# Values hi beside lo as stationary, softmax weights hi beside lo as moving operand, in two of four attention layers

## The chip, the cores and the metric

The kernel runs on the eight cores of one Trainium2 chip. Each core computes one element of the batch of eight and exchanges nothing with the others. The metric is the time of one execution on the device in microseconds (us), that of the slowest core. Five engines share a core's work: TensorE (PE: matmuls; PEld: its weight loads), VectorE (DVE), ScalarE (ACT), GpSimd (POOL) and SyncE (SP), which here only starts the loads.

## What is computed

Four cross-attention layers follow each other on x (112 x 256) with one context (375 x 512). Layers 0, 1 and 3 have 16 heads of 64:

```python
q = hidden_states @ Wq; k = encoder_hidden_states @ Wk; v = encoder_hidden_states @ Wv   # 16 heads of 64
logits = einsum('bhqd,bhkd->bhqk', q, k) * scale + col_bias
probs = softmax(logits, axis=-1)
out = einsum('bhqk,bhkd->bhqd', probs, v)
out = out.reshape(B, HW, HEADS * HEAD_DIM) @ Wo + bo + residual
```

Layer 2 normalises x by its root mean square and has 16 query heads of 16 over 4 key and value heads. All inputs are float32.

## The kernel before

A float32 value is split into a high part (`hi`, rounded to the type fp32r) and the rest (`lo`), and a product is made of three fast passes, hi·hi, hi·lo and lo·hi, that add up in one PSUM bank (`three`, L350 to L358). ACT writes a `hi` as a copy out of PSUM, DVE the `lo` as bank minus hi (L669), POOL the `lo` of weights.

**Units and pairs.** Heads are taken in pairs, eight pairs (`PAIRS`) a layer, n from 0 to 31. The context's keys and values are made in 12 units of four heads (four units for each big layer): two steps `keys` (PE 2.07 us each) and three steps `values` (1.43 us each). They do not depend on x, so they serve as filling between the steps of any layer.

**The steps of a pair.** `scores(n)` (L443) makes both heads' logits in banks 0 and 1. DVE takes their maximum (`maximum`, L719), ACT the exponential with the row sums (`exp`, L590), and the rows are divided by the sums: DVE makes the reciprocal and the multiplication (`normalise`, L731), except that in layers 1 and 2 POOL multiplies the second head (`POOL_NORM`). `transpose(n)` (L472) turns the weights into banks 2 and 3, ACT copies them as `pT_hi` (L594), DVE subtracts for `pT_lo` (L742). `attend(n)` (L486) makes weights times values in bank 6 (`ps_pv`), [128, 224]: stationary are the values of both heads, 128 columns; moving are both heads' weights, 224 columns; three passes over three chunks of 125 keys, nine matmuls. Half of the result is of use: rows 0 to 63 with columns 0 to 111 for the first head, rows 64 to 127 with columns 112 to 223 for the second. ACT copies the first to `oT`, DVE the second (`attended`, L600 and L747), both at once. `output(w)` (L513) multiplies `oT` by a slice of Wo and adds up in bank 7. In layer 2 the keys and values hold hi and lo side by side already.

**Order.** A table `FILL` says for each step of each layer how many filling steps follow it; `order()` makes one list `ORDER` from it, and every engine walks this list in order. ACT and DVE take the exponential and the normalisation of a pair one step after its scores. `LAGS` says how many pairs `transpose` and `attend` lag behind `scores`: (1, 0) in layer 0, (1, 1) later. So between two scores stand one transpose, one attend, one output and the filling. DVE also has a step of the next layers' bias (`token_bias`) behind each of the first 14 attends. `attend(n+1)` waits until bank 6 is read, `output(n)` until `oT` is written.

**Loads.** All are issued by SP. The first 256 columns of layer 0's Wq come with x, the rest (L328) behind the context and the first values' weights.

Of the kernel before, what the change touches and what calls it, by code (L numbers as in the profile page):

```python
# [22 lines left out]
F32R = mybir.dt.float32r  # L23
# [53 lines left out]
def writes_by(layer):  # L77
# [10 lines left out]
)  # L88

QUERY_SLOTS = ((-1, -1, 1), (-1, 0, 0), (-1,), (-1, 0, 0))  # L90

OUT_LATE = (0, 1, 1, 1)

POOL_NORM = (0, 1, 1, 0)
# [4 lines left out]
def pool_heads(n):  # L99

    return sum(POOL_NORM[i // PAIRS] for i in range(n))

# [53 lines left out]
NUMBER = {piece: m for m, piece in enumerate(PIECES)}  # L156

# [26 lines left out]
def program(nc, io, out):  # L184
    with ExitStack() as ctx:
# [3 lines left out]
        def split(name, shape):  # L189
# [15 lines left out]
        v = split("v", [TK, RING, TCH, QW])  # L205
# [3 lines left out]
        pT = split("pT", [TK, 2, TCH, 2, S])  # L209
# [42 lines left out]
            act_ctx act_wk act_wv act_wk2 act_p act_exp act_t act_o act_root  # L252
            dve_ctx dve_p dve_wv dve_max dve_inv dve_norm dve_t dve_o dve_acc dve_step dve_table dve_ms dve_xn
# [14 lines left out]
        def output_rows(n, e):  # L268

            if n // PAIRS != 2:  # L270
                return slice(e * HD, (e + 1) * HD)
            g = 2 * (n % 2) + e
            return slice(g * GROUP_ROWS, (g + 1) * GROUP_ROWS)

# [74 lines left out]
        def _(pe):  # L349
# [122 lines left out]
            def transpose(n):  # L472
                for e in range(2):

                    if e == 1 and POOL_NORM[n // PAIRS]:
                        pe.wait_ge(sems["pool_norm"], pool_heads(n + 1))
                    else:
                        pe.wait_ge(sems["dve_norm"], 2 * n - pool_heads(n) + e + 1)

                    if n:  # L480
                        pe.wait_ge(sems["dve_t"], 2 * (n - 1) + e + 1)
                    for t in range(TCH):
                        last = nc.tensor.transpose(ps_t[e][0:TK, t * S:(t + 1) * S], probs[:, n % HELD, e, t * TK:(t + 1) * TK], ident[0:S, 0:S])  # L483
                    last.then_inc(sems["pe_t"], 1)

            def attend(n):  # L486
                pe.wait_ge(sems["dve_t"], 2 * n + 2)

                if n:
                    pe.wait_ge(sems["act_o"], n)  # L490
                    pe.wait_ge(sems["dve_o"], n)

                def weights(b, t):
                    return pT[b][:, n % 2, t].rearrange("p e s -> p (e s)")
                dst = ps_pv[:, 0:2 * S]
                if n // PAIRS == 2:

                    for t in range(TCH):
                        for b in (HI, LO):
                            last = nc.tensor.matmul(dst, v2[:, t].rearrange("p g d -> p (g d)"), weights(b, t),  # L500
                                                    start=(t == 0 and b == HI), stop=(t == TCH - 1 and b == LO))
                else:
                    u, p = unit_of(n), n % 2
                    pe.wait_ge(sems["dve_p"], NUMBER[("values", u, TCH - 1)] + 1)
                    last = three(dst, lambda a, t: v[a][:, u % RING, t, p * P:(p + 1) * P], weights, TCH)
                last.then_inc(sems["pe_pv"], 1)

            def output(w):
                n = OUTPUT_PAIRS[w]
                layer, i = n // PAIRS, n % PAIRS  # L510
                pe.wait_ge(sems["act_o"], n + 1)
                pe.wait_ge(sems["dve_o"], n + 1)
                first = w == 0 or OUTPUT_PAIRS[w - 1] // PAIRS != layer  # L513
# [33 lines left out]
        def _(act):  # L547
# [17 lines left out]
            def piece(m):  # L565
# [9 lines left out]
                elif kind == "values":  # L575
                    u, t = which
                    last = copy(v[HI][:, u % RING, t, :], src[0:TK, 0:QW])
# [16 lines left out]

            def probs_hi(n):
# [3 lines left out]
                for e in range(2):  # L599
                    act.wait_ge(sems["pe_t"], 2 * n + e + 1)  # L600
                    copy(pT[HI][:, n % 2, :, e, :], chunks(ps_t[e][0:TK], TCH, S)).then_inc(sems["act_t"], 1)
# [15 lines left out]
            for step in ORDER:  # L617
# [3 lines left out]
                elif kind == "attend":  # L621
                    attended(step[1])
# [29 lines left out]
                if scored is not None:  # L652
                    exp(scored)
                    scored = None
# [4 lines left out]
        def _(dve):  # L659
# [34 lines left out]
            def piece(m):  # L694
# [11 lines left out]
                elif kind == "values":  # L706
                    u, t = which
                    last = low(v[LO][:, u % RING, t, :], src[0:TK, 0:QW], v[HI][:, u % RING, t, :])
# [22 lines left out]
            def normalise(n):  # L731
                for e in range(2):
# [3 lines left out]
                    if e == 0 or not POOL_NORM[n // PAIRS]:  # L736
# [4 lines left out]
            def probs_lo(n):  # L741
                for e in range(2):  # L742
                    dve.wait_ge(sems["act_t"], 2 * n + e + 1)
                    low(pT[LO][:, n % 2, :, e, :], chunks(ps_t[e][0:TK], TCH, S), pT[HI][:, n % 2, :, e, :]).then_inc(sems["dve_t"], 1)

            def attended(n):
                dve.wait_ge(sems["pe_pv"], n + 1)  # L747
# [3 lines left out]
                rows = output_rows(n, 1)  # L751
                nc.vector.tensor_copy(oT[rows, w % 2, :], heads_columns(ps_pv[rows], 1)).then_inc(sems["dve_o"], 1)
# [83 lines left out]
        def _(pool):  # L836
# [26 lines left out]
            def scale_probs(n):  # L863

                pool.wait_ge(sems["dve_inv"], 2 * n + 2)
                nc.gpsimd.tensor_tensor(probs[:, n % HELD, 1, :], probs[:, n % HELD, 1, :], row_inv[:, n % HELD, 1:2].to_broadcast([S, T]),  # L866
                                        ALU.mult).then_inc(sems["pool_norm"], 1)
# [6 lines left out]
            for step in ORDER:  # L874
# [24 lines left out]
                if step[0] == "scores" and POOL_NORM[step[1] // PAIRS]:  # L899
# [59 lines left out]
```

## Time and profile before

| | |
|---|---|
| three timed runs | 229.76, 248.29 and 248.88 us, median 248.29 |
| profiled execution | 229.34 us |
| its spans, core by core | 225.1 to 227.1 us |
| granted TensorE clock | 0.998 to 1.000 |
| busy share of the span | PE 96%, weight loads 86%, DVE 69%, ACT 57%, POOL 37% |
| loads | done for the most part by 110 us |

The profiled execution's span is 227.1 us on its slowest core; 2.2 us lie around it. Spans and stretches below are in us from the span's start. A matmul's own duration (some 280 ns) is longer than the distance between two matmuls (some 110 ns), since they overlap; the distance is what a matmul costs.

### The profile page before, as it was taken

Reading aid. Unit: us, or ns where it says so; the run is one execution under the profiler, and the core shown is the slowest. Engines: PE = TensorE matmul, PEld = TensorE weight load, DVE = VectorE, ACT = ScalarE, POOL = GpSimd, SP = SyncE. Lnnn points to the kernel's source line nnn. Section 1 sums busy time; section 2 is a strip of 40 time slices with the busy share of each in tenths; the row PEclk is TensorE's granted clock in tenths of the full one; section 3 lists DMA queues with packets and bytes.
Section 4 is the critical chain, followed back from the end, with each engine's and each line's share of the span. In section 5 each row is a group of like instructions: output and inputs, shape, how many; then the busy total and the mean of one; then the engine's idle time right before and its main releaser. Section 6 shows DMA issues by size and latency. Waiting matters only on the chain.

```text
span 226.7 us, 4428 instructions; the slowest of 8 cores (225.1 to 227.1 us)
## 1 busy us (share of the span) xinstructions
PE 218.4 (96%) x1538; PEld 194.2 (86%) x1538; DVE 157.0 (69%) x460; ACT 128.3 (57%) x336; POOL 83.6 (37%) x117
## 2 busy tenths in 40 slices
PE   5899999999999999999999999999999899999994
PEld 5568999899899998899988898888888799888792
DVE  0637588974799435758668865598898259778981
ACT  2344577763766324479557456379676327546660
POOL 1016556844356131149957250027772600000000
PEclk9999999999999999999999999999999999999999
DMA  5999999963201971002523303000000000000000
GB/s 101 253 319 318 265 252 308 325 231 97 93 18 74 253 228 77 4 0 95 186 93 95 93 0 93 4 0 3 0 0 1 3 0 4 0 0 3 0 0 20
DMA packets 8292, 22.16 MB, mean 98 GB/s; under 512 B 880, under 2 KB 3808, under 8 KB 7888
## 3 DMA queue, kind: packets, MB, share of 16 engines
q1 hardware_dynamic: 8272, 21.90, 32.1%
q8 instruction: 12, 0.20, 0.3%
q14 instruction: 8, 0.07, 0.1%
HBM read 21.78 MB, written 0.11 MB: 97 GB/s over the span
## 4 chain that ended last, share of the span: by engine, by line
PE 88%; DVE 4%; DMA 2%; issue 2%; ACT 2%; POOL 1%; SPq 1%; DVEq 0%; ACTq 0%
PE bank L357 52%; PE bank L483 10%; PE bank L468 7%; PE bank L525 5%; PE bank L407 4%; PE bank L365 4%; DMA first<-in_ctxT_wk 2%; PE bank L500 2%; PE bank L461 1%; DVE pT_lo L669 1%; PE bank L432 1%; PE bank L379 1%; POOL probs L866 1%; ACT pT_hi L549 1%; ACT probs L592 1%
## 5 line engine op out<-in xcount | busy, mean ns | idle before, releaser
L845 POOL TENSOR_TENSOR wv_lo<-wv_raw,wv_hi 128x256 fp32r<-128x256 f32 (+1 forms) x46 | 34.3, 776 | 32.0 <-ACT wv_hi L549 32.0
L357 PE MATMUL bank<-wv_hi,ctxT_hi 128*125 128x256 f32 (+1 forms) x140 | 42.0, 300 | 0.1
L845 POOL TENSOR_TENSOR wk_lo<-wk_raw,wk_hi 128x256 fp32r<-128x256 f32 (+1 forms) x45 | 33.6, 777 | 22.2 <-ACT wk_hi L549 22.1
L357 PE MATMUL bank<-wv_lo,ctxT_hi 128*125 128x256 f32 (+1 forms) x140 | 39.6, 283 | 0.0
L357 PE MATMUL bank<-wv_hi,ctxT_lo 128*125 128x256 f32 (+1 forms) x140 | 39.6, 283 | 0.0
L592 ACT ACTIVATE probs<-probs,neg_max 112x375 f32<-112x375 f32 x64 | 38.2, 605 | 0.0
L549 ACT ACTIVATE pT_hi<-bank 125x336 fp32r<-125x336 f32 x64 | 25.5, 446 | 16.3 <-PE bank L483 16.3
L357 PE MATMUL bank<-ctxT_hi,wk_hi 128*128 128x376 f32 x92 | 32.7, 355 | 0.0
L669 DVE TENSOR_TENSOR pT_lo<-bank,pT_hi 125x336 fp32r<-125x336 f32 x64 | 29.6, 501 | 3.7 <-ACT pT_hi L549 3.5
L357 PE MATMUL bank<-ctxT_lo,wk_hi 128*128 128x376 f32 x92 | 30.8, 335 | 0.0
L357 PE MATMUL bank<-ctxT_hi,wk_lo 128*128 128x376 f32 x92 | 30.7, 333 | 0.0
L483 PEld LDWEIGHTS bank<-ident,probs 112*125 112x125 f32 x192 | 24.2, 188 | 7.4 <-issue 5.1
L483 PE MATMUL bank<-ident,probs 112*125 112x112 f32 x192 | 29.2, 285 | 0.9 <-POOL probs L866 0.8
L866 POOL TENSOR_TENSOR probs<-probs,row_inv 112x375 f32<-112x375 f32 x16 | 13.0, 811 | 42.0 <-DVE row_inv L734 42.0
L357 PEld LDWEIGHTS bank<-wv_hi,ctxT_hi 128*125 128x125 f32 x140 | 26.0, 186 | 2.2 <-issue 1.8
L669 DVE TENSOR_TENSOR kT_lo<-bank,kT_hi 128x376 fp32r<-128x376 f32 x24 | 13.0, 547 | 20.1 <-ACT kT_hi L549 19.9
L738 DVE TENSOR_SCALAR probs<-probs,row_inv 112x375 f32<-112x375 f32 x48 | 25.7, 535 | 1.7
L357 PEld LDWEIGHTS bank<-wv_lo,ctxT_hi 128*125 128x125 f32 x140 | 26.1, 186 | 0.1
L549 ACT ACTIVATE v_hi<-bank 125x256 fp32r<-125x256 f32 x36 | 13.7, 381 | 21.8 <-PE bank L357 20.3
L357 PEld LDWEIGHTS bank<-wv_hi,ctxT_lo 128*125 128x125 f32 x140 | 26.0, 186 | 0.0
L549 ACT ACTIVATE kT_hi<-bank 128x376 fp32r<-128x376 f32 x24 | 11.6, 483 | 24.9 <-PE bank L357 24.8
L669 DVE TENSOR_TENSOR v_lo<-bank,v_hi 125x256 fp32r<-125x256 f32 x36 | 15.1, 422 | 14.1 <-ACT v_hi L549 11.8
(97 smaller groups left out, 448.2 us busy)
## 6 DMA issues: line engine op xcount, KB each, us to landing
wv_raw<-in_wv SPq DMA_DIRECT2D x11, 512.0 KB, 4.5
wk_raw<-in_wk SPq DMA_DIRECT2D x11, 512.0 KB, 6.2
wo<-in_wo SPq DMA_DIRECT2D x3, 1024.0 KB, 13.6
x_wq<-in_wq SPq DMA_DIRECT2D x2, 1024.0 KB, 10.2
first<-in_ctxT_wk SPq DMA_DIRECT2D x4, 316.0 KB, 6.9
x_wq<-in_wq SPq DMA_DIRECT2D x1, 768.0 KB, 12.2
wv_raw<-in_wv_wide SPq DMA_DIRECT2D x1, 640.0 KB, 5.6
rows_in<-in_rows SPq DMA_DIRECT2D x1, 560.0 KB, 18.0
```

The costliest lines, as they stand in the source:

```text
L357: last = nc.tensor.matmul(dst, lhs(a, c), rhs(b, c), start=(i == 0), stop=(i == total - 1))
L365: last = nc.tensor.matmul(piece_bank(NUMBER[("keys", 0, p)])[:, 0:TP], wk_first[:, c, p * P:(p + 1) * P], ctx_raw[:, c, :], start=(c == 0) ...
L407: last = nc.tensor.matmul(dst[:, p * S:(p + 1) * S], wq[:, i % 2, c, first:first + P], x[:, c, :], start=(c == 0), stop=(c == CC - 1))
L468: last = nc.tensor.matmul(ps_s[e][0:S, 0:TP], qT[a][half(e), u % QUARTERS, p, :], kT[b][half(e), u % RING, p, :], start=(a == b), stop=(a ...
L483: last = nc.tensor.transpose(ps_t[e][0:TK, t * S:(t + 1) * S], probs[:, n % HELD, e, t * TK:(t + 1) * TK], ident[0:S, 0:S])
L525: nc.tensor.matmul(ps_o[0:S, 0:C], oT[:, w % 2, :], weights, start=first, stop=(i == PAIRS - 1)).then_inc(sems["pe_wo"], 1)
L549: return nc.scalar.activation(dst, src, ACT.Copy, scale=scale)
L592: nc.scalar.activation(probs[:, n % HELD, e, :], probs[:, n % HELD, e, :], ACT.Exp, bias=neg_max[:, n % HELD, e:e + 1], scale=-1.0, accum_ ...
L669: return nc.vector.tensor_tensor(dst, src, hi.bitcast(F32), ALU.subtract)
L738: nc.vector.tensor_scalar(probs[:, n % HELD, e, :], probs[:, n % HELD, e, :], row_inv[:, n % HELD, e:e + 1], None, ALU.mult).then_inc(sems ...
L845: return nc.gpsimd.tensor_tensor(dst, raw, hi.bitcast(F32), ALU.subtract)
L866: nc.gpsimd.tensor_tensor(probs[:, n % HELD, 1, :], probs[:, n % HELD, 1, :], row_inv[:, n % HELD, 1:2].to_broadcast([S, T]), ALU.mult).th ...
```

## The change

In layers 0 and 1 (`ATTEND` = "dve") the values of one head are stored as 64 columns of hi beside 64 columns of lo, and its transposed weights as 112 columns of hi beside 112 of lo. One matmul with 128 stationary and 224 moving columns then makes all four products hi·hi, hi·lo, lo·hi and lo·lo of one head, in four quarters of the bank. Three chunks for each of two heads make six matmuls for a pair. The products must be summed: DVE adds the two halves of rows 0 to 63 for both heads with one `tensor_reduce` of 448 elements, and then, for each head, adds the first 112 columns of rows 64 to 127; rows 64 to 127 of the other 112 columns (lo·lo) are left out. ACT no longer copies `oT` in these layers. Layers 2 and 3 keep their scheme; their operands lie in the new tensors. In layer 0 the first head's multiplication by the reciprocal goes from DVE to ACT (`NORM`). `FILL` and `QUERY_SLOTS` are changed, so the filling stands elsewhere, and at the start a `queries` step moves ahead of the first `values`.

```diff
-    {"queries": "4100", "scores": "30000000", "transpose": "12122210", "attend": "00000001", "output": "01100011", "turn": "1"},
+    {"queries": "2120", "scores": "20000000", "transpose": "12111211", "attend": "10011010", "output": "01010011", "turn": "1"},
...
-POOL_NORM = (0, 1, 1, 0)
+NORM = (("act","dve"),("dve","pool"),("dve","pool"),("dve","dve"))
+
+ATTEND = ("dve","dve","plain","plain")
...
-        v = split("v", [TK, RING, TCH, QW])
+        v = sb("v", [TK, RING, TCH, 2 * QW], F32R)
...
-        pT = split("pT", [TK, 2, TCH, 2, S])
+        pT = sb("pT", [TK, 2, TCH, 2, 2, S], F32R)
+        summed = sb("summed", [HD, 2, 2, S])
...
                 if n:
-                    pe.wait_ge(sems["act_o"], n)
                     pe.wait_ge(sems["dve_o"], n)
+                    if attended_by(n, "plain"):
+                        pe.wait_ge(sems["act_o"], attended_by(n, "plain"))
...
-                    last = three(dst, lambda a, t: v[a][:, u % RING, t, p * P:(p + 1) * P], weights, TCH)
+                    if ATTEND[n // PAIRS] == "plain":
+                        last = three(both, lambda a, t: v[:, u % RING, t, a * QW + p * P:a * QW + (p + 1) * P], lambda b, t: pT[:, n % 2, t, :, b, :], TCH)
+                    else:
+
+                        for e in range(2):
+                            for t in range(TCH):
+                                last = nc.tensor.matmul(ps_pv[:, products(e)], v[:, u % RING, t, (2 * p + e) * P:(2 * p + e + 1) * P],
+                                                        pT[:, n % 2, t, e].rearrange("p part s -> p (part s)"), start=(t == 0), stop=(t == TCH - 1))
...
+            def scale_probs(n):
+                for e in range(2):
+                    if NORM[n // PAIRS][e] == "act":
+                        act.wait_ge(sems["dve_inv"], 2 * n + e + 1)
+                        copy(probs[:, n % HELD, e, :], probs[:, n % HELD, e, :], row_inv[:, n % HELD, e:e + 1]).then_inc(sems["act_norm"], 1)
...
+                nc.vector.tensor_reduce(summed[:, n % 2], ps_pv[0:HD, 0:4 * S].rearrange("p (e part s) -> p e s part", e=2, part=2),
+                                        op=ALU.add, axis=AX.X).then_inc(sems["dve_sum"], 1)
+                dve.wait_ge(sems["dve_sum"], attended_by(n + 1, "dve"))
+                for e in range(2):
+                    last = nc.vector.tensor_tensor(oT[half(e), w % 2, :], ps_pv[HD:P, products(e, 1)], summed[:, n % 2, e], ALU.add)
+                last.then_inc(sems["dve_o"], 1)
```

Where the work stands on the engines is shown at three places (a name is the tile that a row writes, behind the arrow what it reads; `bank` is PSUM). First DVE, layer 0, behind the third pair's weights; before:

```order
L669 TENSOR_TENSOR pT_lo<-bank,pT_hi 125x3x112 [waits act_t] x2
L734 RECIPROCAL row_inv<-row_sum 112x1 [waits act_exp]
L738 TENSOR_SCALAR probs<-probs,row_inv 112x375 [waits dve_inv]
L734 RECIPROCAL row_inv<-row_sum 112x1 [waits act_exp]
L738 TENSOR_SCALAR probs<-probs,row_inv 112x375 [waits dve_inv]
L669 TENSOR_TENSOR kT_lo<-bank,kT_hi 128x376 [waits act_p]
L752 COPY oT<-bank 64x112 [waits pe_wo,pe_pv]
L683 SCALAR_TENSOR_TENSOR chosen<-col,tok,chosen 112x375
```

and now:

```order
L703 TENSOR_TENSOR pT<-bank,pT 125x3x112 [waits act_t] x2
L768 RECIPROCAL row_inv<-row_sum 112x1 [waits act_exp] x2
L772 TENSOR_SCALAR probs<-probs,row_inv 112x375 [waits dve_inv]
L703 TENSOR_TENSOR kT_lo<-bank,kT_hi 128x376 [waits act_p]
L791 TENSOR_REDUCE summed<-bank 64x224 [waits pe_wo,pe_pv]
L795 TENSOR_TENSOR oT<-bank,summed 64x112 [waits dve_sum]
L795 TENSOR_TENSOR oT<-bank,summed 64x112
L717 SCALAR_TENSOR_TENSOR chosen<-col,tok,chosen 112x375
```

One multiplication has gone from DVE, and three instructions stand where one copy stood. Second PE, the end of layer 1 (the last pair's attend, the last two outputs, and `keys2`); before:

```order
L525 MATMUL bank<-wo,oT 112x256 [waits dve_o,act_o]
L357 MATMUL bank<-pT_hi,v_hi 128x224 [waits dve_o,dve_p,act_o,dve_t]
L357 MATMUL bank<-pT_lo,v_hi 128x224
L357 MATMUL bank<-pT_hi,v_lo 128x224
...
L525 MATMUL bank<-wo,oT 112x256 [waits dve_o,act_o] x2
L357 MATMUL bank<-ctxT_hi,wk_hi 128x376 [waits pool_wk2,dve_p]
```

and now:

```order
L551 MATMUL bank<-wo,oT 112x256 [waits dve_o]
L529 MATMUL bank<-pT,v 128x224 [waits dve_p,dve_o,dve_t]
L529 MATMUL bank<-pT,v 128x224 x5
L551 MATMUL bank<-wo,oT 112x256 [waits dve_o] x2
L379 MATMUL bank<-ctxT_hi,wk_hi 128x376 [waits pool_wk2,dve_p]
```

Nine matmuls have become six, and the second of the two outputs stands behind the attend with one output between, as before. Third PE at the start, behind the first keys; before:

```order
L365 MATMUL bank<-first 128x376 [waits dma_ctx3]
L365 MATMUL bank<-first 128x376
L379 MATMUL bank<-wv_raw,first 125x256 [waits dma_wv0]
L379 MATMUL bank<-wv_raw,first 125x256 x3
L357 MATMUL bank<-wv_hi,ctxT_hi 125x256 [waits dve_ctx,dve_wv,pool_wv,dve_p]
```

and now:

```order
L387 MATMUL bank<-first 128x376 [waits dma_ctx3]
L387 MATMUL bank<-first 128x376
L429 MATMUL bank<-x_wq 128x112 [waits dma_wq0]
L429 MATMUL bank<-x_wq 128x112 x3
L401 MATMUL bank<-wv_raw,first 125x256 [waits dma_wv0,dve_p]
L401 MATMUL bank<-wv_raw,first 125x256 x3
L429 MATMUL bank<-x_wq 128x112 [waits dve_p]
```

The second group of queries has moved ahead of the first values, and the third group ahead of the second values.

## Rows read from the trace of the kernel before

**Rows 1.** The page: instructions by engine, and PE over 40 slices of the span.

```profile
PE 218.4 (96%) x1538; PEld 194.2 (86%) x1538; DVE 157.0 (69%) x460; ACT 128.3 (57%) x336; POOL 83.6 (37%) x117
...
PE   5899999999999999999999999999999899999994
```

**Rows 2.** Stretches: length, busy us of PE, PEld, DVE, ACT, POOL, then clock.

```profile
24.00:56.00 32.00, 32.00 (x238) 29.70 (x236) 24.32 (x68) 20.45 (x51) 18.85 (x27) 1.00 0.78 251
56.00:80.00 24.00, 23.97 (x180) 22.26 (x177) 18.73 (x49) 14.24 (x36) 11.19 (x15) 1.00 0.33 109
83.90:111.00 27.10, 27.10 (x195) 24.96 (x194) 17.41 (x54) 16.32 (x43) 12.78 (x17) 1.00 0.15 56
111.00:138.00 27.00, 26.97 (x200) 24.52 (x199) 20.52 (x56) 16.26 (x43) 14.55 (x21) 1.00 0.26 90
165.00:179.00 14.00, 12.67 (x92) 10.54 (x91) 10.63 (x37) 9.55 (x28) 6.83 (x10) 1.00 0.01 2
189.00:205.00 16.00, 16.00 (x122) 14.16 (x121) 12.95 (x43) 8.64 (x27) 0.00 (x0) 1.00 0.01 2
```

**Rows 3.** Timeline of PE, pair 5's attend: first and last of nine, then output.

```profile
60.39 0.27 PE L357 MATMUL bank<-pT_hi,v_hi 125*128 125x224 f32 x1
...
61.28 0.27 PE L357 MATMUL bank<-pT_hi,v_lo 125*128 125x224 f32 x1
61.38 0.59 PE L525 MATMUL bank<-wo,oT 128*112 128x256 f32 x2
```

**Rows 4.** Groups by form on DVE: count, busy us, mean ns.

```profile
L738 DVE TENSOR_SCALAR probs<-probs,row_inv 112x375 f32<-112x375 f32 x48 | 26.3, 548 | 1.7
L669 DVE TENSOR_TENSOR v_lo<-bank,v_hi 125x256 fp32r<-125x256 f32 x36 | 15.1, 421 | 14.1 <-ACT v_hi L549 11.9 <-ACT v L549 2.0
L669 DVE TENSOR_TENSOR kT_lo<-bank,kT_hi 128x376 fp32r<-128x376 f32 x24 | 13.1, 547 | 20.6 <-ACT kT_hi L549 20.4
L752 DVE COPY oT<-bank 64x112 f32<-64x112 f32 x24 | 6.7, 278 | 3.0 <-PE bank L357 2.3
L774 DVE TENSOR_REDUCE is_low<-ident 128x1 f32<-128x64 f32 x1 | 0.2, 220 | 0.6 <-POOL ident L839 0.6
```

**Rows 5.** The same view of ACT.

```profile
L549 ACT ACTIVATE kT_hi<-bank 128x376 fp32r<-128x376 f32 x24 | 11.6, 483 | 25.9 <-PE bank L357 24.8 <-PE bank L365 1.0
L549 ACT ACTIVATE oT<-bank 64x112 f32<-64x112 f32 x24 | 6.1, 255 | 11.2 <-PE bank L357 11.1
```

**Rows 6.** Timeline, layer 0, one pair: bias step, transposes, pT_lo.

```profile
61.89 1.36 DVE L687 SCALAR_TENSOR_TENSOR chosen<-chosen 112x375 f32<-112x375 f32 x1
...
62.61 0.91 PE L483 MATMUL bank<-ident,probs 112*125 112x112 f32 x6
...
64.23 0.92 DVE L669 TENSOR_TENSOR pT_lo<-bank,pT_hi 125x336 fp32r<-125x336 f32 x2
```

**Rows 7.** Chain that ended last: scores, transposes, a `values` step, a `keys` step.

```profile
61.98 0.70 PE bank L468 x6
62.67 0.84 PE bank L483 x6
...
80.68 1.43 PE bank L357 x12
...
87.74 2.07 PE bank L357 x12
```

**Rows 8.** Timeline, end of layer 1: last outputs, copy of oT.

```profile
136.88 1.28 PE L525 MATMUL bank<-wo,oT 128*112 128x256 f32 x4
...
137.08 0.28 DVE L752 COPY oT<-bank 64x112 f32<-64x112 f32 x1 [0.30 <-PE bank L357]
```

**Rows 9.** Timeline at the start: load of Wq's rest, first values.

```profile
5.19 0.79 SPq L328 DMA_DIRECT2D x_wq<-in_wq  x1
...
16.56 1.89 PE L379 MATMUL bank<-wv_raw,first 128*125 128x256 f32 x8
```

**Rows 10.** Loads: count, KB each, us from issue to landing.

```profile
x_wq<-in_wq SPq DMA_DIRECT2D x1, 768.0 KB, 11.6
```

More of the change, by code:

```diff
@@ L83, with normed, attended_by @@
 FILL = (
[4 rows of a table removed]
-)
-QUERY_SLOTS = ((-1, -1, 1), (-1, 0, 0), (-1,), (-1, 0, 0))
-OUT_LATE = (0, 1, 1, 1)
-POOL_NORM = (0, 1, 1, 0)
[4 rows of a table added]
+)
+QUERY_SLOTS = ((-1, -1, 0), (-1, 0, 1), (0,), (-1, 0, 2))
+OUT_LATE = (1, 1, 1, 1)
+NORM = (("act","dve"),("dve","pool"),("dve","pool"),("dve","dve"))
+ATTEND = ("dve","dve","plain","plain")
 LAGS = ((1, 0), (1, 1), (1, 1), (1, 1))
-def pool_heads(n):
-    return sum(POOL_NORM[i // PAIRS] for i in range(n))
+def normed(engine, n, e):
+    return sum(NORM[i // PAIRS][j] == engine for i in range(n + 1) for j in range(2) if (i, j) <= (n, e))
+def attended_by(n, scheme):
+    return sum(ATTEND[i // PAIRS] == scheme for i in range(n))
 def order():
@@ L156 @@
 NUMBER = {piece: m for m, piece in enumerate(PIECES)}
+assert NUMBER[("keys", 0, 1)] == NUMBER[("keys", 0, 0)] + 1
 SCORES_BANK = {("keys", 0, 1): 0, ("queries", 0, 0): 1, ("queries", 1, 0): 1, ("queries2", 0): 1, ("queries", 2, 0): 1,
@@ L273, in output_rows, with products, by_head, value_heads @@
             return slice(g * GROUP_ROWS, (g + 1) * GROUP_ROWS)
+        def products(e, parts=2):
+            return slice(e * 2 * S, (e * 2 + parts) * S)
+        def by_head(src):
+            return src.rearrange("p (h d) -> p h d", d=HD)
+        def value_heads(u, t, part):
+            if ATTEND[BIG[u // QUARTERS] if u < 2 * QUARTERS else 3] == "plain":
+                return by_head(v[:, u % RING, t, part * QW:(part + 1) * QW])
+            return v[:, u % RING, t].rearrange("p (h part d) -> p h part d", part=2, d=HD)[:, :, part]
         def half(e):
@@ L473, in transpose @@
                 for e in range(2):
[L475 to L478, printed above, removed]
+                    engine = NORM[n // PAIRS][e]
+                    pe.wait_ge(sems[f"{engine}_norm"], normed(engine, n, e))
                     if n:
@@ L499, in attend @@
                         for b in (HI, LO):
-                            last = nc.tensor.matmul(dst, v2[:, t].rearrange("p g d -> p (g d)"), weights(b, t),
+                            last = nc.tensor.matmul(both, v2[:, t].rearrange("p g d -> p (g d)"), pT[:, n % 2, t, :, b, :],
                                                     start=(t == 0 and b == HI), stop=(t == TCH - 1 and b == LO))
@@ L510, in output @@
                 layer, i = n // PAIRS, n % PAIRS
-                pe.wait_ge(sems["act_o"], n + 1)
                 pe.wait_ge(sems["dve_o"], n + 1)
+                if ATTEND[layer] == "plain":
+                    pe.wait_ge(sems["act_o"], attended_by(n + 1, "plain"))
                 first = w == 0 or OUTPUT_PAIRS[w - 1] // PAIRS != layer
@@ L576, in piece @@
                     u, t = which
-                    last = copy(v[HI][:, u % RING, t, :], src[0:TK, 0:QW])
+                    last = copy(value_heads(u, t, HI), by_head(src[0:TK, 0:QW]))
                     if u == V2_UNIT:
@@ L621, in _ @@
                 elif kind == "attend":
-                    attended(step[1])
+                    if ATTEND[step[1] // PAIRS] == "plain":
+                        attended(step[1])
                     if step[1] == 2 * PAIRS - 1:
@@ L898, in _ @@
                     scored = None
-                if step[0] == "scores" and POOL_NORM[step[1] // PAIRS]:
+                if step[0] == "scores" and "pool" in NORM[step[1] // PAIRS]:
                     scored = step[1]
```

32 lines of the change are left out of this document (18 added, 14 removed), and 6 rows, old and new, of the table FILL.

## The prediction

> **What bounds the kernel now.** I read the page first: PE is busy for 218.4 of its span, nine tenths or more in nearly every slice [rows 1]. Then the stretches, all at a granted clock of 1.00, the level of 2.4 GHz: from 24 to 80 us (layer 0) and from 83.9 to 138 us (layer 1) PE stands still for 0.03 us each time [rows 2]. So in the two layers that change, PE bounds, and a microsecond of its work taken away is a microsecond of time, as long as no other engine makes it wait. The next engine is DVE: busy for 43.1 of 56 us in layer 0 and for 37.9 of 54.1 us in layer 1, 20.5 of 27 in that layer's second half [rows 2]. That leaves 12.9 and 16.2 us. Only late in layer 2 does PE wait, 1.3 us between 165 and 179 [rows 2].
>
> **What PE gains.** An attend's nine matmuls start at 60.39 and the output behind them at 61.38, 0.11 us each [rows 3]. The new matmuls have the same 128 stationary and 224 moving columns and the same type, so I give them the same 0.11. Three fewer in each of 16 pairs are 48 x 0.11 = 5.3 us less. Had each of the six cost as much as one and a half of the old, the gain would be nothing; nothing in size or type differs, so I leave that out.
>
> **What DVE gains and loses.** From v_lo (256 elements, 421 ns) and kT_lo (376, 547) an element costs 1.05 ns and an instruction 152 ns [rows 4]. The only reduction shown, 64 elements into one, took 220 ns, which fits [rows 4]. The new reduction reads 448 elements: 152 + 470 = 0.62 us. Two additions of 112 elements cost 0.27 each, like the copy of that size, 0.278 [rows 4], and some 0.04 pass between reduction and addition. That is 1.20 us for a copy of 0.28: 0.92 more a pair, 14.7 in all. From below, if an element written and not one read set the pace, the reduction takes 0.39 and the surplus is 0.7. From above, if its reading, which jumps by 112 elements each time, cost two slots an element, it takes 1.09 and the surplus is 1.4. No row shows such jumps, so I take the rows with even reading. In layer 0 eight multiplications leave DVE, 0.548 us each in the mean [rows 4]: 4.4 back. ACT gets them for some 0.48 (kT_hi has as many elements, 483 ns) and loses sixteen copies of 0.255 [rows 5]: about even, and ACT is busy for 34.7 of layer 0's 56 us [rows 2], so I cost that at nothing; if ACT were late, its exponentials of the next pair would be late by 0.5.
>
> A page's rule speaks against the even reading. The Trainium skill, "Vector Engine (DVE) Microarchitecture Reference", section 5.2 (Measured stream behaviour), says a stream runs at full rate only in runs of two neighbouring words, and that one which jumps at each element costs 1.7 to 2.5 ns an element. An estimate by that page is 0.93 to 1.27 us for the reduction. It was measured in SBUF, this one reads PSUM, and no row of this trace jumps so. By the rule the total would come out as in the second rival below.
>
> **Where DVE's surplus comes onto the path.** Three kinds of places.
>
> Inside layer 0, lag (1, 0): attend(n) needs pT_lo(n), and DVE makes that behind the sum of pair n-1, a bias step and the maximum of pair n+1. In one pair of before, the transposes began at 62.61, the bias step (stretched to 1.36 us) ended at 63.25, and pT_lo was done at 65.15 [rows 6]. Put 0.92 ahead of it and it is 66.07. The transposes take 0.84, a `keys` step 2.07 and a `values` step 1.43 [rows 7], which brings PE to 65.5 or 64.9: it waits for 0.5 to 1.2 where one such step stands behind the transpose. Where the bias step is not stretched, DVE is some 0.6 earlier and the wait is 0 to 0.6. By the new table pairs 2, 3 and 6 have one step there and little between the last attend and the scores. I take 0.35 for each, 1.0 in all; nothing to 2.5.
>
> Inside layer 1, lag (1, 1): the attend uses weights made a pair earlier, so only the queue's length counts. In 111 to 138 six attends are added to: 20.5 + 5.5 = 26.0 busy us of 25 to 27 [rows 2]. That is full. But DVE's idle time lies there where PE is in filling steps, and the new table puts four filling steps into pair 14. I take 0.4; nothing to 3.
>
> At the end of layer 1 nothing hides it: attend(15), one output, and then an output that needs pair 15's oT. Before, its copy ran from 137.08 to 137.36 beside the previous output [rows 8]. Now 1.20 in place of 0.28 is straight on the path, and everything behind it (sum over the layer, normalisation, layer 2's queries) with it: 0.9. At the end of layer 0 a `values` step stands between, 1.43, so nothing. What is late next is only the following output, which waits for no one else.
>
> **The start.** The rest of Wq was issued at 5.19 and takes 11.6 from issue to landing, 16.8, or 17.6 if counted from the issue's end at 5.98 [rows 9, 10]. The first values began at 16.56 [rows 9], and now queries that need this load stand ahead of them: a wait of 0.2 to 1.0. The view's time to landing runs from the issue, so I take 0.2. The queries themselves only change their place.
>
> **Layers 2 and 3.** Their operands change place only, and no term comes of it. Eleven instead of ten filling steps stand in layer 2, six instead of eight in layer 3. Layer 2's waits (1.3 us) get smaller by perhaps 0.5; in layer 3 DVE is busy for 12.95 of 16 us [rows 2] and with less filling ahead may cost 0.2. Net -0.3; -1 to 1.
>
> **The sum.** 229.34 - 5.3 + 1.0 + 0.4 + 0.9 + 0.2 - 0.3 = 226.2 us, 1.4% below. It is made against the profiled execution's own 229.34 us (span 227.1 and 2.2 around it), which lies beside the lowest timed run, 229.76. The other two, and so the median of 248.29, are 8% above, and nothing in this profile belongs to them; I forecast for an execution like the profiled one.
>
> **The rivals.**
>
> First, DVE's idle time takes it all but at the end of layer 1. For it: 12.9 and 16.2 us are free against 10.3 added [rows 2]. Against it: layer 0's short way from pT_lo to the attend. 229.34 - 5.3 + 0.9 + 0.2 - 1.0 (layers 2 and 3 at their good end) = 224.1.
>
> Second, the jumping reduction costs two slots an element: 0.47 more in each of 16 pairs. The end of layer 1 pays 0.5, layer 0's three places 1.4, and layer 1's second half, with six times 0.47 in a full queue, another 1. 226.2 + 2.9 = 229.1, no change.
>
> Third, slower: DVE becomes the bound. In layers 0 and 1 it must work 10.3 us more in order, and if the idle time before was all waiting for ACT and PE that moves along with it, none of the surplus fits: 229.34 + 10.3 - 5.3 = 234.3 at the worst. It decides from the point where less than half (5 us) of the surplus falls into idle time; beyond that it is slower than before. For it: layer 1's second half comes out at 26.0 of 25 us. Against it: DVE stood idle for 20.6 and 14.1 us ahead of kT_lo and v_lo [rows 4], waiting for ACT's copy at the end of a filling step, and this idle time can be used by work that is ready earlier.
>
> **How the numbers follow.** The forecast (224.7 to 228.3) has a chance of 0.48, the first rival 0.22, the second 0.17 (up to 230.5), the third 0.13 (230.5 to 234.5). The range leaves out the third and the lowest tip of the first: 223.6 to 230.5. 2% is about what a measurement of this kernel can tell from no change; that is 224.75 and 233.9. Faster by over 2% is the first rival and little else, 0.23; slower is the end of the third, 0.04; within 2% 0.73.
>
> **What the profile after would show.** Six matmuls of an attend 0.11 us apart (else the gain is mis-sized). The reduction's group at 620 ns (by the second rival 1,090), the additions at 270. PE busy for about 213. Waits of PE for DVE: under 2.5 in layers 0 and 1 together, with one of 0.9 ahead of layer 1's last output. DVE idle between attends of layer 1. The prediction is wrong if PE waits for over 5 us in layers 0 and 1 together, if the first waits of the start exceed 1 us, or if layer 3, short of filling, waits where it did not.

## The result, and the profile after

| | before | after |
|---|---|---|
| timed runs, median | 229.76 (the undisturbed one of the three), 229.63 over the 19 taken beside the experiments | 232.56 (231.50 to 232.92) |
| profiled execution | 229.34 | 232.72 |
| its spans | 225.1 to 227.1 | 227.3 to 230.6 |

The ratio after to before is 1.0138 with a 95% interval of 1.0104 to 1.0172: slower by 1.4%, where 1.4% faster was forecast. Ratios leave out executions in which one half of the chip was disturbed or that took over 1.5% more than the quickest of the same kernel; where a median below looks too high for its ratio, it has such runs in it.

The page of the kernel after, the rows that answer to [rows 1]:

```profile
PE 215.7 (94%) x1490; PEld 190.9 (83%) x1490; DVE 169.7 (74%) x484; ACT 129.0 (56%) x328; POOL 83.6 (36%) x117
...
PE   7969999998999999999988995999999999999995
...
PEclk9997999999999999999999999799999999999999
```

PE has less to do, but there are holes in its row: one in the third slice, and some in slices 21 to 25, where layer 1 ends. The clock dips in slices 4 and 26, behind each. The stretches of the same core (3), cut at the turns of the layers (columns as in [rows 2]):

```profile
0.00:24.80 24.80, 20.26 (x86) 15.63 (x86) 10.35 (x26) 7.83 (x14) 5.62 (x13) 0.93 0.88 256
24.80:82.50 57.70, 56.28 (x412) 51.80 (x411) 45.75 (x126) 38.24 (x88) 32.32 (x43) 1.00 0.56 172
82.50:110.00 27.50, 27.50 (x200) 25.45 (x200) 18.36 (x57) 16.43 (x43) 11.99 (x17) 1.00 0.34 110
110.00:147.50 37.50, 32.42 (x215) 28.69 (x215) 33.72 (x79) 19.23 (x45) 17.75 (x25) 0.95 0.22 71
147.50:188.00 40.50, 39.54 (x287) 34.91 (x286) 30.19 (x95) 25.49 (x72) 15.90 (x21) 1.00 0.00 1
```

In 110 to 147.5 PE stands for 5.1 us and DVE is busy for 33.7 of 37.5. What PE waited for in layer 1 (82 to 147), groups of PE:

```profile
L379 PE MATMUL bank<-wv_hi,ctxT_hi 128*125 128x256 f32 (+1 forms) x37 | 11.0, 297 | 1.2 <-DVE kT_lo L703 1.2
L529 PE MATMUL bank<-pT,v 125*128 125x224 f32 x48 | 7.2, 285 | 1.7 <-issue 1.7
L551 PE MATMUL bank<-wo,oT 128*112 128x256 f32 x16 | 5.3, 414 | 0.9 <-DVE oT L795 0.9
L490 PE MATMUL bank<-kT_hi,qT_hi 64*112 64x376 f32 x16 | 3.4, 422 | 1.0 <-DVE neg_max L762 1.0
```

Three of the waits are put down to three different products of DVE. For the fourth, 1.7 us ahead of an attend, the view names no one; the timeline shows it start 0.10 us behind the sum of the pair before:

```profile
140.30 0.57 DVE L795 TENSOR_TENSOR oT<-bank,summed 64x112 f32<-64x112 f32 x2
...
140.97 0.90 PE L529 MATMUL bank<-pT,v 125*128 125x224 f32 x6 [1.73 <-issue]
```

So DVE is late as a whole. Its groups over the whole run say what on it became longer:

```profile
L791 DVE TENSOR_REDUCE summed<-bank 64x224 f32<-64x448 f32 x16 | 9.7, 604 | 0.0
L795 DVE TENSOR_TENSOR oT<-bank,summed 64x112 f32<-64x112 f32 x32 | 8.9, 277 | 0.8
...
L721 DVE SCALAR_TENSOR_TENSOR chosen<-chosen 112x375 f32<-112x375 f32 x3 | 4.6, 1525 | 0.1
L717 DVE SCALAR_TENSOR_TENSOR chosen<-col,tok,chosen 112x375 f32<-112x375 f32 x3 | 4.4, 1480 | 0.1
L725 DVE SCALAR_TENSOR_TENSOR first<-chosen,gain 112x375 f32<-112x375 f32 x2 | 4.0, 2022 | 0.1
```

The sum costs what it was priced at. But L717, L721 and L725 are steps of the bias, which the change did not touch, and their means of 1.5 to 2.0 us hide one execution each that is far longer. The timeline of DVE and POOL shows two of them:

```profile
122.09 0.57 DVE L795 TENSOR_TENSOR oT<-bank,summed 64x112 f32<-64x112 f32 x2
122.39 2.81 POOL L889 TENSOR_TENSOR wv_lo<-wv_raw,wv_hi 128x256 fp32r<-128x256 f32 x4
122.69 2.91 DVE L721 SCALAR_TENSOR_TENSOR chosen<-chosen 112x375 f32<-112x375 f32 x1
...
134.82 0.57 DVE L795 TENSOR_TENSOR oT<-bank,summed 64x112 f32<-64x112 f32 x2
135.12 2.80 POOL L889 TENSOR_TENSOR wv_lo<-wv_raw,wv_hi 128x256 fp32r<-128x256 f32 x4
135.42 2.92 DVE L725 SCALAR_TENSOR_TENSOR first<-chosen,gain 112x375 f32<-112x375 f32 x1
138.37 0.55 DVE L703 TENSOR_TENSOR kT_lo<-bank,kT_hi 128x376 fp32r<-128x376 f32 x1
```

A bias step that starts 0.30 us behind the start of POOL's four weight subtractions stands until all four are done. The third (L717, at 110.48) took 3.22 us beside a run from 110.50 that followed POOL's multiplication without a gap. In the kernel before the same three steps took 0.83, 0.55 and 0.61 us. The first of them met a run too, but far inside it:

```profile
106.09 3.25 POOL L845 TENSOR_TENSOR wv_lo<-wv_raw,wv_hi 128x256 fp32r<-128x256 f32 x4
...
107.22 0.83 DVE L683 SCALAR_TENSOR_TENSOR chosen<-col,tok,chosen 112x375 f32<-112x375 f32 x1
```

**Where the time went, layer by layer.** Medians over the cores, in us. S is the start of the first scores; layers 0, 1 and 2 run from there to the next `turn`'s first transpose, layer 3 to the end of the span.

| kernel | S | layer 0 | layer 1 | layer 2 | layer 3 | span |
|---|---|---|---|---|---|---|
| before | 22.69 | 56.97 | 60.05 | 40.37 | 46.25 | 226.35 |
| after | 23.56 | 56.92 | 63.99 | 40.89 | 42.69 | 228.15 |
| filling steps moved, worth | 0 | +1.43 | +0.64 | +1.43 | -3.50 | 0 |
| attend on PE | 0 | -2.64 | -2.64 | 0 | 0 | -5.28 |
| left: waits | +0.87 | +1.16 | +5.94 | -0.91 | -0.06 | |
| forecast of that | +0.2 | +1.0 | +1.3 | together | -0.3 | |

The price of the filling is that of the steps moved ([rows 7]: 1.43 for `values`, 2.07 for `keys`). Lengths of layers 1 to 3 agree on nearly all cores within 0.1; S scatters by 2 us, and the slowest core (3) is 2.4 us above the median span. The exceptions are cores 0 and 3, where layer 1 took 64.9 and 65.0 us: behind the last waits of the layer (1.7 and 0.87 us) PE's granted clock was 0.57 (140 to 144 us) on one and 0.55 (144 to 147) on the other, and 1.00 on the other six.

**The start.** On core 3:

```profile
11.61 2.37 PE L387 MATMUL bank<-first 128*128 128x376 f32 x7
16.19 1.34 PE L429 MATMUL bank<-x_wq 128*128 128x112 f32 x8 [2.21 <-DMA x_wq<-in_wq]
17.32 3.44 PE L401 MATMUL bank<-wv_raw,first 128*125 128x256 f32 x8
```

PE waits 2.21 us for the rest of Wq; then the first values take 3.44 us, where before they took 1.89 [rows 9]. The granted clock is 0.93 in this stretch, part of it at the lower level of 1.2 GHz behind PE's standing. Over the eight cores this wait was 0, 0.9, 0.5, 2.2, 1.5, 0.8, 2.2 and 0.4 us; before, no core had it. The two with 2.2 (3 and 6) are the only ones with such slow first values (3.44 and 3.54 us, the others 1.90), and the two with the longest spans, 230.6 and 229.9.

### The profile page after: what moved, and what is told of

Same layout as the page of the kernel before. It is cut to its first block, busy times and chain, and to the rows that moved or that the text cites. A ratio compares the mean times of both kernels' runs of the same rounds, so it can differ in the third digit from the quotient of the medians.

```text
span 230.6 us, 4307 instructions; the slowest of 8 cores (227.3 to 230.6 us)
## 1 busy us (share of the span) xinstructions
PE 215.7 (94%) x1490; PEld 190.9 (83%) x1490; DVE 169.7 (74%) x484; ACT 129.0 (56%) x328; POOL 83.6 (36%) x117
## 4 chain that ended last, share of the span: by engine, by line
PE 65%; DVE 14%; DMA 11%; issue 3%; ACT 2%; SPq 2%; POOL 1%; DVEq 0%
PE bank L379 36%; PE bank L503 8%; DMA wk_raw<-in_wk 6%; DMA x_wq<-in_wq 5%; PE bank L490 5%; PE bank L429 4%; PE bank L551 4%; DVE probs L762 3%; DVE pT L703 3%; PE bank L518 3%; PE bank L529 2%; PE bank L483 2%; DVE summed L791 1%; PE bank L401 1%; DVE chosen L717 1%
## 5 line engine op out<-in xcount | busy, mean ns | idle before, releaser
L575 ACT ACTIVATE pT<-bank 125x336 fp32r<-125x336 f32 x64 | 25.4, 448 | 18.7 <-PE bank L503 18.4
L379 PE MATMUL bank<-ctxT_lo,wk_hi 128*128 128x376 f32 x92 | 31.3, 340 | 0.0
L703 DVE TENSOR_TENSOR pT<-bank,pT 125x336 fp32r<-125x336 f32 x64 | 29.4, 501 | 1.5 <-ACT pT L575 1.2
L703 DVE TENSOR_TENSOR v<-bank,v 125x256 fp32r<-125x256 f32 (+1 forms) x39 | 15.6, 408 | 17.9 <-ACT v L575 17.3
L503 PE MATMUL bank<-ident,probs 112*125 112x112 f32 x192 | 28.6, 284 | 0.0
L575 ACT ACTIVATE v<-bank 125x256 fp32r<-125x256 f32 (+1 forms) x39 | 14.0, 368 | 22.9 <-PE bank L379 19.9
L379 PEld LDWEIGHTS bank<-ctxT_hi,wk_hi 128*128 128x128 f32 x92 | 17.8, 194 | 1.8 <-issue 1.0
```

The costliest lines, as they stand in the source:

```text
L379: last = nc.tensor.matmul(dst, lhs(a, c), rhs(b, c), start=(i == 0), stop=(i == total - 1))
L575: return nc.scalar.activation(dst, src, ACT.Copy, scale=scale)
L703: return nc.vector.tensor_tensor(dst, src, hi.bitcast(F32), ALU.subtract)
```

## The experiments

**The change taken in halves.** One run has the new tables and `NORM` with the old attention product, the other the new product and layout with the old tables and the old split of the multiplications.

```diff
-ATTEND = ("dve","dve","plain","plain")
+ATTEND = ("plain","plain","plain","plain")
```

> The changed kernel with the old scheme in all layers: nine matmuls in three passes, ACT and DVE copy oT; the new order of the filling, the new start and ACT's multiplication in layer 0 stay. Theory C (collision): what cost the time is that in layer 1 three of DVE's bias steps, which read two SBUF tiles, start while POOL is in a run of four subtractions, and stand until the run ends (3.22, 2.91 and 2.92 us against 0.55 to 0.61 before). With the copy back in place of the sum, DVE reaches the step 0.9 us earlier and ACT's next split, and so POOL, starts later, so the steps should be short again: 231 us or less, bias steps under 1 us. Theory Q (queue): DVE's surplus of 0.92 us a pair itself fills its queue: the time comes back as well, by the same amount, with no step's duration needed. Theory T (tables): the new order and start are what cost, and this kernel is as slow as the changed one or slower, 232 to 236.

Measured: 231.26 us, ratio 1.0092 (1.0056 to 1.0128). S 23.79, layer 0 58.40, layer 1 61.26; no bias step of layer 1 took over 0.96 us.

```diff
-NORM = (("act","dve"),("dve","pool"),("dve","pool"),("dve","dve"))
+NORM = (("dve","dve"),("dve","pool"),("dve","pool"),("dve","dve"))
(FILL, QUERY_SLOTS and OUT_LATE those of before)
```

> The kernel before with the new scheme in layers 0 and 1 and nothing else: old order, old start, DVE multiplies both heads in layer 0. Theory C: it depends on whether the bias steps of layer 1 meet POOL's runs; the sum comes 0.9 later and ACT no longer waits for the attend, so I expect them to meet, 231 to 235 us, with two or more bias steps near 3 us. Theory Q: DVE has 10.3 + 4.4 us more than before, 233 or more, with bias steps near 0.6. Theory T: 225 to 227, faster than before.

Measured: 230.52 us, 1.0049 (1.0031 to 1.0067). Layer 0 57.91, layer 1 60.97, both 0.9 longer than before although PE has 2.64 us less in each: DVE's surplus took back about 3.6 us in either. Its bias steps took 0.42 to 1.12 us, so none stood for 3 us, where I had expected two or more. Neither half is quicker than before; the 3 us stands need both, since they hang on when a step starts.

**Are the long bias steps the cause?** Three edits of the kernel after. First, the same work in another place: the bias step ahead of the sum on DVE.

```diff
-                    attended(step[1])
-
                     if step[1] < 2 * BIAS_STEPS:
                         token_bias(1 + step[1] // BIAS_STEPS, step[1] % BIAS_STEPS)
-                    elif step[1] == 2 * BIAS_STEPS:
+                    attended(step[1])
+
+                    if step[1] == 2 * BIAS_STEPS:
```

> The changed kernel, but each bias step stands ahead of the pair's sum on DVE and not behind it; same work. Theory C: the steps run before POOL's run begins, no step over 1.5 us, layer 1 shorter by some 5 us, 226 to 228 in all. Theory Q: DVE's work is the same, so at most 0.5 us is won, 231 to 232.5; the sum comes later by 0.6, which could even cost. Theory T: no change.

Measured: 228.41 us, 0.9935 (0.9907 to 0.9963), 2.0% under the kernel after. Layer 1 fell from 63.99 to 60.56, its bias steps took 0.41 to 0.59 us. PE's waits in it are now only two, at its end: 1.2 us for the last `oT` and 1.0 for layer 2's normalised x (0.2 before the change). Second, layer 1's bias steps, which make layer 3's bias, left out (that bias is not made anew):

```diff
-                    if step[1] < 2 * BIAS_STEPS:
+                    if step[1] < PAIRS:
```

> The changed kernel without the six bias steps that stand in layer 1 (they make layer 3's bias, which is left out). Theory C: 6 steps of some 0.6 us and 7.3 us of standing go; PE waits in layer 1 shrink from 5.1 us between 110 and 147.5 to about 1 (the sum ahead of the last output), 225.5 to 227. Theory Q: 3.6 us of DVE work goes and nothing else, 229 to 230. Theory T: no change, 232.

Measured: 226.63 us, 0.9883 (0.9836 to 0.9931); layer 1 59.23. So with the steps in good places only 1.3 us of layer 1 is theirs, and with the steps in bad places 4.8. Third, another way to change the timing: ACT waits for the sum, as it did before when it made a copy of its own, so that it issues the next weights' hi, and POOL starts, later.

```diff
                     if ATTEND[step[1] // PAIRS] == "plain":
                         attended(step[1])
+                    else:
+                        act.wait_ge(sems["dve_o"], step[1] + 1)
```

> The changed kernel; ACT waits at each attend of layers 0 and 1 until the pair's oT is written, before it goes on to copy the next weights' hi. DVE's program is unchanged; only POOL's run of four subtractions starts later, some 2.2 us behind the attend in place of 1.1. Collision: the bias step is then over before the run begins, so no step over 1.5 us, turn to turn in layer 1 61 us or less against 64.0, in all 229 to 231. Queue: DVE's work is what it was and ACT is later, so layer 1 stays at 64 or becomes longer, 232.5 to 234.

Measured: 232.84 us, 1.0145 (1.0100 to 1.0190). Layer 1 fell to 61.49 and no bias step in it took over 1.22 us, but layer 0 rose by 3.1 us to 60.04, where ACT is now late for the next pair. The total alone lies where the rival, DVE's queue, had it (232.5 to 234); layer 1, where the long steps stood, went the other way.

**Why does a step stand so long?** The steps L717, L721 and L725 read two operands from SBUF, L715 and L723 one, and in the kernel after those took at most 0.93 us beside POOL. So the second operand was a suspect. Here the three steps and L719 read one (layer 3's bias is then not the reference's):

```diff
+                if i == 2 and k in (2, 3, 4, 6):
+                    last = nc.vector.tensor_scalar(... the same output, one SBUF operand ...)
```

> The changed kernel; the four of layer 3's seven bias steps that read two SBUF tiles read one in its place (comparison or product with a column only; layer 3's bias is then not the reference's), at the same place of the program. If it is the second SBUF input that makes a step stand through POOL's whole run of four, the steps take 0.4 to 1.0 us, as the one-input steps do beside POOL now (0.93, 0.89), layer 1 falls from 64.0 to 60 or less and the whole to 227 to 229. If any DVE step that meets POOL's run stands as long, or if the place and not the inputs decides, they stay at 3 us and the time at 232.

Measured: 231.42 us, 1.0085 (1.0057 to 1.0112). They still stand, 3.03, 2.72 and 2.72 us at the same three places; one of them:

```profile
119.50 2.80 POOL L892 TENSOR_TENSOR wv_lo<-wv_raw,wv_hi 128x256 fp32r<-128x256 f32 x4
...
119.79 2.72 DVE L713 TENSOR_SCALAR chosen<-chosen 112x375 f32<-112x375 f32 x1
```

So a second operand is not needed for it. The other suspect is that POOL's four subtractions follow each other without a gap. So POOL waits after each until it has completed:

```diff
                 for c in range(CTC):
                     low(wk[LO][:, u % 2, c], ...).then_inc(sems["pool_wk"], 1)
+                    pool.wait_ge(sems["pool_wk"], CTC * (u - 1) + c + 1)
(and so in values_weights)
```

> The changed kernel with one edit: after each of POOL's weight subtractions POOL waits until that one has completed before it starts the next, so the four (2.8 us in a row) no longer run without a gap. My theory: the three bias steps of layer 1 that stood 2.9 to 3.2 us stood because they started together with such a run and got no turn until it had ended; with gaps a step gets its turn at the first one, so it stands about one subtraction (0.7 to 1.2 us), layer 1 (between the transposed results of layers 1 and 2) falls from 64.0 to 60.5 to 61.5 us, and the time is 228.5 to 230. The rival, that the step waits for something else (POOL's multiplication before it, or the memory row it reads): still 2.7 us or more at these places and 232.5.

Measured: ratio 1.0058 (1.0006 to 1.0110), about 231.0 us. Layer 1 fell to 60.08, and the same step 0.29 us behind the start of such a run takes 0.85 us:

```profile
118.44 2.56 POOL L889 TENSOR_TENSOR wv_lo<-wv_raw,wv_hi 128x256 fp32r<-128x256 f32 x3
118.73 0.85 DVE L721 SCALAR_TENSOR_TENSOR chosen<-chosen 112x375 f32<-112x375 f32 x1
119.61 0.55 DVE L762 CUSTOM_DVE_ANT_0 probs<-bank,first 112x375 f32<-112x375 f32 x1
```

The mechanism came out as expected and the total 1 us higher than that. On the slowest core S is 26.4: there PE waited 2.79 us for the rest of Wq at a granted clock of 0.81 behind it, which is the matter of the start and not of the gaps. Layer 2, though, is 0.4 us longer with the gaps (41.25). The bias steps of core 3 from 26 us on that met a run of POOL's weight subtractions, in seven kernels (before, after, the two halves, ACT waiting, one operand, gaps), sorted by when the step began against the run (steps that first met POOL's multiplication or addition to x_base, and more than its last 0.1 us, are left out):

| the step began | POOL's run | cases | it took, us |
|---|---|---|---|
| 0.38 to 0.05 before the run's start | without gaps | 3 | 0.42 to 1.00 |
| 0.02 before to 0.30 after the run's start | without gaps | 6 | 2.72 to 3.22 |
| 0.33 after | without gaps, a longer subtraction (1.28) ahead of the four | 1 | 1.36 |
| 0.58 to 2.9 after | without gaps | 33 | 0.41 to 1.14 |
| 0.24 before | with gaps | 1 | 0.61 |
| 0.25 and 0.29 after | with gaps | 2 | 0.88, 0.85 |
| 0.5 to 2.4 after | with gaps | 8 | 0.41 to 0.91 |

All eight cores say the same. In the kernel after and in the one with one operand, the three steps took 2.71 to 3.23 us on every core, 48 cases, all begun between 0.03 us before and 0.30 us after the run's start. With gaps the two steps at 0.25 to 0.30 us took 0.84 to 0.89 on every core. And four steps of layer 0 (two with the scheme alone, two with one operand) that began 0.32 to 0.44 us after the start of such a run without gaps took 0.70 to 0.81.

One rival is not tested. In all 48 cases POOL's multiplication stood right ahead of the four subtractions; in the four short ones it did not. That multiplication alone is not enough, since with gaps it stands there too (0.85 us), and with the scheme alone a step 0.75 us into a run behind it took 1.07. But whether the steps stand by their moment, or only where the multiplication leads the run as well, no run here separates. Two steps with the scheme alone that began 0.03 us before a run whose predecessor was another run of subtractions took 0.98 and 0.99.

**What is it worth to put right both?** The bias step ahead of the sum, and the filling of the first piece as before, so that the first values stand ahead of the queries again:

```diff
-    {"queries": "2120", ...
+    {"queries": "4100", ...
```

> The changed kernel with each bias step ahead of the pair's sum, and with the order of before at the start (first queries, keys, two values, then the second queries), so that no queries wait for Wq's rest ahead of the first values. Against the same kernel with the new start: the first scores come at 22.7 instead of 24.0 us in the median core and the cores lie closer together, 226 us, 1.5% below the kernel before. If the start is not what costs there, 228.4 as without it.

Measured: 225.48 us, 0.9815 (0.9778 to 0.9852): 1.9% under before, 3.2% under the kernel after. The wait for Wq's rest is gone on all eight cores; its page:

```profile
PE 212.7 (95%) x1490; PEld 188.7 (84%) x1490; DVE 162.2 (72%) x484; ACT 129.0 (58%) x328; POOL 84.4 (38%) x117
...
PEclk9999999999999999999999999999999999999999
```

Against the bias edit alone (228.41) the start is worth 2.9 us by the medians and 2.8 by the ratios: S falls from 24.09 to 22.50 (the bias edit's profiled execution was its slowest, 232.01 us), and the slowest core's span from 224.6 to 226.9 in the runs of that ratio to 223.0 to 224.0. Next, with ACT making the first head's multiplication in layer 1 as well:

```diff
-NORM = (("act","dve"),("dve","pool"),("dve","pool"),("dve","dve"))
+NORM = (("act","dve"),("act","pool"),("dve","pool"),("dve","dve"))
```

> As the last, and ACT multiplies the first head in layer 1 too, as in layer 0; DVE has 8 x 0.5 us less there. If DVE's queue still costs in layer 1 (2.5 us of waits are left there), 1 to 1.5 us less than the last; if what is left lies in the chain at the end of the layer alone (sum, layer result, normalisation), no change, or more where ACT's copies come later.

Measured: 225.44 us, 0.9801 (0.9749 to 0.9854). Layer 1 is 1.1 us shorter (59.51), as expected if DVE's work still cost there, but the intervals of the two ratios overlap, so the total shows no gain. In the profiled execution one core hides it: core 5 has a span of 224.0 and 59.72 us in layer 0, as against 220.6 to 221.8 and about 56.2 on most others. There ACT waited 3.09 us for a load of Wk, PE 2.00 us for the `pT` behind it, and the granted clock from 40 to 60 us was 0.91. Next, POOL's gaps on top of the better order:

> The bias step ahead of the sum, the first piece's filling as before, and POOL's waits between its weight subtractions. Theory: no bias step stands any more in either, so the gaps can give back only what the steps of the turn lose beside POOL (0.9 in place of 0.45 us each, under 1 us in sum): 224.8 to 225.6. The rival, that the gaps make POOL late for the keys' and values' pieces: 226.5 or more.

Measured: 0.9901 (0.9850 to 0.9953), about 227.4 us, the rival's side. Layer 1 is the same (60.56), layer 2 is 0.7 us longer (41.23), and there PE waits for POOL's multiplication. S was 26.3 and 25.8 on two cores, where `values` waited 1.9 us; but ahead of that ACT had waited 2.6 and 3.3 us for a load of Wk, and that the gaps caused this is not shown. A gap is only worth its price where a step stands.

**What is the scheme itself worth?** The same order and start with the old product in all layers:

> The quickest version so far (bias step ahead of the sum, first piece's filling as before) with the former attention product in all layers, so that the scheme is taken away and the filling stays. Theory: the scheme pays less than its 5.3 us of PE, about 1.6 in layer 0 and 0.7 in layer 1 by the lengths of the layers in the earlier runs: 227.8 here against 225.5. Rival one, the scheme is worth its whole 5.3 us once the stands are gone: 230.8. Rival two, the filling tables alone make the gain: 225.5.

Measured: 228.88 us, 0.9970 (0.9949 to 0.9992), against 225.48, between the 227.8 expected and the first rival's 230.8: the scheme is worth 3.4 us of its 5.3 by the times. The layers show 2.7 of it, 2.1 in layer 0 (58.38 to 56.30) and 0.65 in layer 1 (61.24 to 60.59); the rest has no place in them. And the move of the bias step in the kernel before:

> The kernel before with one edit: the bias step of a pair stands ahead of its outputs' rounding on DVE, not behind it. Its bias steps took 0.55 to 0.82 us in layer 1, so by my theory (the move cures only the meeting with POOL's run, which before does not have) the time stays at 229.6, within 0.5. The rival, that the move is a better order for any kernel: 228.5 or less.

Measured: 230.62 us, 1.0037 (1.0007 to 1.0066), a little slower: layers 0 and 1 got 0.5 and 0.4 us longer. I had expected no change within 0.5; it is twice that, and to the other side than the rival. The move is no better order as such, it only takes the steps away from POOL's starts.

## Why the prediction was wrong, point by point

- **PE bounds, and a microsecond less on it is one less in time.** Right for PE as such. Six matmuls of an attend on core 3 pass in 0.67 us (58.92 to 59.59), 0.11 each, and 48 fewer are 5.3 us, as summed. PE's busy time was forecast at 213 and is 215.7 on core 3, with its low clock; with the two mishaps gone it is 212.7.
- **DVE's prices.** Right: reduction 604 ns for 0.62, additions 277 for 0.27. The second rival, a reduction that is slow because it jumps (1,090 ns), is out. The Trainium skill's "Vector Engine (DVE) Microarchitecture Reference", section 5.2, which I read for the slow rate, also tells of a one-source operation whose reads alternate between two regions at each element, with one word written for two read, and that it ran at the full read rate. That is nearer to this reduction, and the trace agrees with it. ACT's multiplications take 607 ns, not 480, which was hidden, as the kernel with them in layer 1 too shows.
- **Layer 0, +1.0.** Right in size, 1.16 by the layers, and in part by luck. Of the three places named, pair 2 waited 0.42 us for pT on all cores, behind a bias step stretched to 0.92 us; with the bias step ahead of the sum and the old start, that wait is gone. Pair 3 waited 0 to 1.00 us: on core 7 behind a bias step of 1.12 us, on the others by how long ACT had waited for a load of Wk (2.05 us ahead of the wait of 1.00 on core 3, 0.8 on the two cores without one), a path that the prediction did not have. Pair 6 did not wait.
- **Inside layer 1, +0.4, and its end, +0.9.** This step failed: 1.3 was forecast and 5.9 came, 3.4 of it by the place of the bias steps. The wait of 0.87 for oT ahead of the last output is there as described, but one of 1.7 stands ahead of it, where the last attend waited for the sum of the pair before. The range given for the inside, nothing to 3, was made by adding up busy times of DVE (20.5 + 5.5 of 27), with each old instruction at its old length. The three bias steps became 7.1 us longer together (9.05 for 1.99), and that is not a matter of a full queue. A sign stood in the rows: the bias step of 1.36 us in [rows 6] in place of 0.55. I took "stretched" as given and did not ask by what. The run of POOL beside it began 0.33 us ahead of it. With the bias steps ahead of the sum the surplus inside the layer makes PE wait nowhere, and the end costs 2.0 us more than before (1.2 for `oT`, 1.0 for x against 0.2): so the queue was priced high enough and the end too low.
- **The start, +0.2.** Failed: 0.87 in the median, 2.2 of wait on the slowest cores, and a lower clock behind it. The landing was right (16.2 to 16.9). But 16.56 [rows 9] is when the latest of the eight cores before began its first values; the others began at 12.62 to 16.31. Core 3 after was ready at 13.98 and waited. That an early core waits would cost nothing by itself, since the slowest one sets the time; the lower clock behind a wait of 2.2 us made the early cores the slowest. I had set the landing against one core's start, and had no term for the clock.
- **Layers 2 and 3, -0.3.** -0.97. Layer 3, short of filling, did not wait.
- **The rivals.** The third, DVE as the bound with a slower kernel, is the one that came nearest in its outcome (230.5 to 234.5 at 0.13), and by the waits of layer 1 (5.9 us left) its condition, over 5 us of surplus that find no idle time, would seem to hold. But the surplus itself was not the cause: at the same surplus, in another order, layer 1 is 3.4 us shorter. Two of the three signs given for a wrong prediction came true: waits over 5 us in layers 0 and 1, and first waits of the start over 1 us.

What moved the steps onto POOL's starts: before, ACT copied its half of `oT` and only then wrote the next weights' hi, on which POOL waits [rows 5]; now it does not stop there, and DVE reaches the bias step 0.9 us later, behind the sum. So both now come at the same moment, in three pairs of layer 1. The kernel with ACT waiting moved one of the two and the stands went, the one with the bias step first moved the other. What stays open is why a step that starts 0.30 us after POOL's run gets no turn between the four, and one that starts 0.32 us or more after does, or what the multiplication ahead of the run has to do with it.

The Trainium skill, "SBUF — State Buffer", section "Who interferes with whom", says that DVE and GpSimd share one pair of ports under an exclusive lock, that a DVE operation with two SBUF inputs or in a two-port mode takes part in it, `tensor_scalar` among them, that `tensor_reduce` does not, and that who issues first decides. The runs agree in who is hit, the one-operand `tensor_scalar` included (2.72 us), and in that the reduction was not: it took 0.61 us (at 109.23 on core 3) beside an addition of POOL's that had begun 0.32 us before it; in how long, they go beyond one instruction: four subtractions held the step to the end of all four, and with gaps between them it took 0.3 us more than alone.

## What to carry to other kernels

Before a change delays one of two engines that contend, look at where the other's back-to-back runs begin against the work that follows the change: a move of 0.9 us can turn a 0.6 us instruction into one of 3. An instruction that is stretched anywhere in the trace of before is a warning, to be priced at its worst case and not at its mean. A load's landing is to be set against the earliest and the latest core's readiness in the new order: the core that waits longest may come out last, by the clock.

## What the runs showed that I had not expected

- A DVE step on 112 x 375 floats, 0.41 to 0.61 us alone, took 2.71 to 3.23 us in all 48 cases where it began from 0.03 us before to 0.30 us after the start of POOL's four subtractions with a multiplication right ahead of them, and 0.84 to 0.89 where POOL paused after each.
- It makes no difference there whether the step has one operand in SBUF or two.
- A wait of 2.2 us of PE at the start was followed by a granted clock of 0.70 from 15 to 20 us on core 3, and first values of 3.44 in place of 1.89 us; on a core with no such wait the clock stayed at 1.00.
